# Attention over four images: q and k in DRAM by head, row, part and token, and value products one tile in a step

**Profiler page.** The page is one execution under the profiler, slowest core; times in us unless marked ns, Lnnn a source line. Parts: engine busy times, 40 slices in busy tenths (PEclk is TensorE's granted clock), DMA queues, the critical chain, the costliest instruction groups (busy, mean ns, idle before and its releaser), DMA issues.

```text
span 2452.7 us, 38237 instructions
## 1 busy us (share of the span) xinstructions
PE 1994.2 (81%) x14330; PEld 1117.9 (46%) x14330; DVE 1333.2 (54%) x2616; ACT 1183.0 (48%) x2287; POOL 723.5 (29%) x1046
## 2 busy tenths in 40 slices
PE   3888776877876688776878856639999999999998
PEld 2323322622322622232622213627776777777775
DVE  4766655885653887564687624813333433333332
ACT  2599783487873298774389953302121212212121
POOL 1255201545431355441345621431111111111111
PEclk8889987888987889887878887869999999999999
DMA  4454210174420155330053210072224223221221
GB/s 134 131 135 132 83 51 1 60 184 147 133 81 12 34 167 160 125 115 24 1 150 124 84 65 1 27 258 32 35 36 105 35 31 110 32 35 31 32 32 22
DMA packets 194547, 195.52 MB, mean 80 GB/s; under 512 B 123046, under 2 KB 158442, under 8 KB 194426
## 3 DMA queue, kind: packets, MB, share of 16 engines
q1 hardware_dynamic: 168314, 111.19, 16.7%
q0 software_dynamic: 24512, 78.04, 12.1%
q10 hardware_dynamic: 1600, 4.72, 0.6%
HBM read 83.51 MB, written 88.36 MB: 70 GB/s over the span
## 4 chain that ended last, share of the span: by engine, by line
PE 51%; DVE 16%; DMA 10%; ACT 10%; issue 7%; POOL 5%; SPq 2%; ACTq 0%; DVEq 0%; POOLq 0%
PE ps L1328 17%; PE ps L1343 15%; PE ps L1144 5%; ACT ps L892 5%; ACT E L900 4%; PE ps L1168 3%; DVE E L1721 3%; PE ps L1155 3%; PE ps L1090 2%; DVE mn L1593 2%; DVE st L1353 2%; PE ps L1083 2%; DMA at<-in_L_ffn_w_dram 2%; DMA tT<-xg_d 2%; DMA lrow_d<-LT 1%
## 5 line engine op out<-in xcount | busy, mean ns | idle before, releaser
L1593 DVE TENSOR_REDUCE mn<-ps 128x1 f32<-128x1024 f32 x384 | 467.6, 1219 | 170.5 <-PE ps L1155 166.9
L1018 ACT ACTIVATE h<-ps,b1T 128x256 f32<-128x256 f32 x408 | 171.4, 471 | 661.5 <-PE ps L1328 661.5
L900 ACT ACTIVATE E<-ps 128x1024 f32<-128x1024 f32 x384 | 395.8, 1031 | 144.4 <-PE ps L1168 140.0
L892 ACT ACTIVATE ps<-ps,mn 128x1024 f32<-128x1024 f32 x384 | 420.9, 1096 | 77.5 <-DVE mn L1593 77.5
L1328 PE MATMUL ps<-tT,w1s 128*128 128x256 f16 x3672 | 410.3, 274 | 46.5 <-DMA tT<-xg_d 46.5
L1328 PEld LDWEIGHTS ps<-tT,w1s 128*128 128x128 f16 x3672 | 361.0, 98 | 94.0 <-DMA tT<-xg_d 47.4
L1343 PE MATMUL ps<-w2s,h 128*128 128x384 f16 x2448 | 403.4, 326 | 0.0
L1168 PE MATMUL ps<-qs,ks 119*128 119x512 f16 x768 | 266.2, 432 | 124.7 <-ACT E L900 63.0
L1155 PE MATMUL ps<-ks,qs 96*128 96x512 f16 x768 | 262.3, 428 | 119.3 <-ACT ps L892 84.6
L1343 PEld LDWEIGHTS ps<-w2s,h 128*128 128x128 f16 x2448 | 239.5, 98 | 154.6
L840 POOL DMA_INDIRECT out_dram<-yo,meta x68 | 106.0, 1559 | 687.8 <-DVE yo L1786 626.5
(11 more groups left out here) (228 smaller groups left out, 2110.0 us busy)
## 6 DMA issues: line engine op xcount, KB each, us to landing
qk_d<-stg SPq DMA_DIRECT2D x72, 256.0 KB
at<-in_L_ffn_w_dram POOLq DMA_DIRECT2D x24, 768.0 KB, 6.4
w_d<-at POOLq DMA_DIRECT2D x48, 384.0 KB, 4.1
qs<-qk_d SPq DMA_DIRECT2D x48, 192.0 KB, 3.1
ks<-qk_d SPq DMA_DIRECT2D x48, 192.0 KB, 4.2
w1s<-w_d POOLq DMA_DIRECT2D x6, 1152.0 KB, 7.0
w2s<-w_d POOLq DMA_DIRECT2D x6, 1152.0 KB, 12.3
xb<-in_x_dram SPq DMA_DIRECT2D x4, 1536.0 KB, 8.6
```

What stands on the lines that cost most here:

```text
L892: nc.scalar.activation(scratch, scratch, ACT.Exp, bias=mn[r % 2][:, k:k + 1], scale=-1.0, accum_out=rsum[r % 2][:, k:k + 1]).then_inc(exps ...
L900: nc.scalar.activation(E[:, t, :], p2_slot.rearrange("p a n -> p (a n)"), ACT.Exp, scale=-1.0, accum_out=csum[:, t:t + 1]).then_inc(probs, 1)
L1018: last = nc.scalar.activation(h32[:, o, :], bank(q % 3)[:, (o % 2) * TT:(o % 2 + 1) * TT], ACT.Gelu, bias=b1T[:, e * FO + o:e * FO + o + 1 ...
L1593: nc.vector.tensor_reduce(mn[r % 2][:, k:k + 1], p1_slots[g % 2].rearrange("p a n -> p (a n)"), axis=AX.X, op=ALU.min).then_inc(maxima, 1)
```

**Old kernel.**

| | before |
|---|---|
| median of three runs | 2452.66 us (2444.36 to 2460.48) |
| profiled execution: its own time, its span | 2454.46 us, 2452.7 us |
| TensorE matmul busy | 1994.2 us (81%) |
| VectorE busy | 1333.2 us (54%) |
| ScalarE busy | 1183.0 us (48%) |
| GpSimd busy | 723.5 us (29%) |
| mean granted TensorE clock | 0.888 of full speed |
| chain that ended last | PE 51%, DVE 16%, DMA 10%, ACT 10%, issue 7% |

**Reference program.**

```python
qkv = x.reshape(B, N, C) @ W_qkv.T                   # B 4, N 1024, C 384
q, k, v = ...                                        # by head: (B, 12, N, 32)
attn = softmax(einsum('bhnd,bhmd->bhnm', q, k) * scale, axis=-1)
gw = q_all @ W_gp.T
oh = one_hot(argmax(gw, -1), 20)
G = einsum('bng,bmg->bnm', oh, oh)
attn = attn * Gh                                     # G for six heads, 1 - G for the others
attn = attn / (attn.sum(axis=2, keepdims=True) + 1e-08)
out = einsum('bhnm,bhmd->bhnd', attn, v)
return out @ W_proj.T
```

**Change tried.** q and k lie in DRAM as (head, channel row, part, token) instead of (head, part, channel row, token). The stores and loads follow. The value products of head r - 3, which went two tiles at a time in steps 7, 0, 2 and 3, go one tile at a time in steps 7 and 0 to 5, with the eighth tile also in step 5. The eviction moves from step 5 to step 6, and the store of a head from step 6 to step 7.

```diff
-        qk_d = dram("qk_d", (2, 2, NH, 3, HD, N), F16)
+        qk_d = dram("qk_d", (2, 2, NH, HD, 3, N), F16)
...
-                    sp.dma_start(qk_d[b % 2, qk, h0:h0 + 4, r], stg[part][:, j, :]).then_inc(staged[j % 3], 16)
+                    sp.dma_start(qk_d[b % 2, qk, h0:h0 + 4, :, r].rearrange("h d n -> (h d) n"), stg[part][:, j, :]
+                                 ).then_inc(staged[j % 3], 16)
...
-                    sp.dma_start(dst[0:3 * HD, :], qk_d[b % 2, qk, hh].rearrange("r d n -> (r d) n")
+                    sp.dma_start(dst[0:3 * HD, :], qk_d[b % 2, qk, hh].rearrange("d r n -> (d r) n")
                                  ).then_inc(head_loaded[par], 16)
...
-                        if k == 6 and in_group(r, 3):
+                        if k == 7 and in_group(r, 3):
                             store_head(r - 3)
...
-            def pvs(h, u):
-
-                pe.wait_ge(values_scaled, h * 2 + u // 2 + 1)
-                if u == 0 and h > 0:
+            def pvs(h, t):
+
+                pe.wait_ge(values_scaled, h * 2 + t // 4 + 1)
+                if t == 0 and h > 0:
 
                     pe.wait_ge(head_out, h)
-                for t in (2 * u, 2 * u + 1):
-                    quarters(vp[:, t, :], E[:, t, :], t == 0, t == NT - 1).then_inc(values_used, 1)
+                quarters(vp[:, t, :], E[:, t, :], t == 0, t == NT - 1).then_inc(values_used, 1)
...
                         if k == 7 and r >= LAG:
                             pvs(r - LAG, 0)
-                        if k in (0, 2, 3) and in_group(r, 3):
-                            pvs(r - 3, (0, 2, 3).index(k) + 1)
-                for u in range(1, 4):
-                    pvs(b * NH + NH - 1, u)
+                        if k < 6 and in_group(r, 3):
+                            pvs(r - 3, k + 1)
+                        if k == 5 and in_group(r, 3):
+                            pvs(r - 3, NT - 1)
+                for t in range(1, NT):
+                    pvs(b * NH + NH - 1, t)
...
-                        if k == 5 and in_group(r, 3):
+                        if k == 6 and in_group(r, 3):
                             evict(r - 3)
```

**Estimate beforehand.** The prediction took a chain between TensorE and ScalarE to bound the attention stage. From 2452.7 us it took 13 us for spread value products and 3 us for the layout, giving 2437 us, range 2408 to 2463.

**After the run.** Faster: a run takes 3.0% less time than it did.

The changed kernel takes 2377.8 us (median; 2376.5 to 2383.2) against 2455.0 us before it: 0.9695 of the time, 95% interval 0.9658 to 0.9732, some 75 us less. The forecast was 2437 us, range 2408 to 2463.

A forecast was written before the change was run, and what follows sets the result against it.

The forecast's parts named there:

- priced the layout at 3 us: Stores of q and k: evenly spaced rows may spread better over the DMA engines; 3 us counted as gain.
- the only wait on a store that the queue showed, 10.6 us: DRAM transfers of q and k: only the first load is seen to wait for a store, 10.6 us.
- later stores run two groups ahead of their use: Stores after the first load's: they run two groups ahead of their use; the layout gain counted was 3 us.
- The spread value products were priced at 13 us: Attention, half of the steps without projection: bursts cut into halves save 0.28 us a head, 13 us for 48 heads.
- where projections run beside the scores little is won: Attention steps with a projection: TensorE exceeds 2.13 us anyway; two steps cost 6.73 us before, 6.74 after.
- the 0.14 us of each two steps: Attention steps without projection: two steps cost 4.40 us before and 4.26 after spreading the value products.
- the floor that the prediction named: Attention step: ScalarE's two exponentials, 1096 and 1031 ns, take about 2.13 us.
- The way to the slower side: Last value product one step before eviction: VectorE stalls 0.5 us for each of 48 heads, about 2465 us; slower: 0.10.

**Why the prediction was wrong.**

The main cause of the measured outcome: the stores of q and k, 72 of 256 KB, ran on 4 of the 16 DMA engines and now run on all, because the new order in DRAM spaces the rows evenly, so that a store's destination is 128 rows instead of 4 heads by 32 rows. Between 44 and 56 us the kernel before moved 102 GB/s with 0.26 of the DMA engines busy and four packets under way at once, while no other engine worked; after, the same stores run at 370 to 395 GB/s with 16 or more packets under way. With the layout alone the kernel took 0.9805 of the time (0.9788 to 0.9821), some 48 of the 75 us; with that layout and an unused row behind each head, so that the store keeps a destination of 4 heads outermost, 0.9978 (0.9957 to 1.0000); with the old layout and one store for each head, 32 rows outermost, 0.9819 (0.9795 to 0.9843). The Trainium skill, in "DMA: Bandwidth & Descriptors", section "Why a DMA increments its semaphore by 16 and not by 1", says that the engines of a copy are the largest number up to 16 that divides the slowest dimension of both patterns; for 4 heads that is 4. These runs agree: 0.26 of the DMA engines with 4 outermost.

Where the prediction failed is above all one term: it priced the layout at 3 us, and it measured 48. It did ask whether the stores would spread better over the DMA engines, and took the only wait on a store that the queue showed, 10.6 us, as the most it could be. About 12 us did go there, since the first row minimum starts at 50.4 us instead of 62.5. The step behind it was that later stores run two groups ahead of their use, so nothing waits for them. That is true of q and k, and misses who else uses the four engines.

The logarithm rows of each head, 8 KB, go to DRAM and back with three steps to spare. Directly behind stores of q and k their way to DRAM took 5.8 to 11.6 us in seven places, with the layout alone 1.4 to 4.0, and their load back was slowed too. The products that need them stood still for 5.3, 6.3, 7.4, 8.9 and 14.5 us; for the last two the profile names no releaser, but they start 0.09 us after the load of the logarithms has landed. All in all TensorE's long idle times before a transposed score product were 56 us before and 9 with the layout alone. The wait was charged to the small transfer, not to the large one, and so it could not be found under the tensor that the change touches. The view of SP's waits had it: 146.5 us in 47 waits for the logarithm store, up to 11.2 us each, although most of these stores are back 1.4 us after their issue; with the layout alone it is 86.5 us in 41.

The spread value products were priced at 13 us. With the order alone the kernel took 0.9957 of the time (0.9935 to 0.9980), some 10 us; with the layout in place it is worth more, 19 us by the medians of 2396.6 and 2377.8 us and 27 by the ratios of 0.9805 and 0.9695. So 13 is near what the order brings alone and too low beside the fast stores, and where it came near there was luck in it, for the gain is not where the sum had it. From first row minimum to first row minimum, in one execution each with the layout alone and with both, 11 heads of images one, two and three take 213.1 and 206.9 us, 220.3 and 223.6, 219.6 and 219.4: where projections run beside the scores little is won, as forecast. The last image wins 6.2 us (181.9 and 175.7), and the three stretches between images (from the start of an image's last group of steps to the next image's first) win 10.5 together, which the sum did not have.

In heads without projections more is won than the 0.14 us of each two steps. Four heads of the last image, with the layout alone and then with both (busy times of TensorE, its weight loads, VectorE, ScalarE and GpSimd; granted clock; DMA share; GB/s):

```profile
1264.00:1336.50 72.50, 60.71 (x385) 15.91 (x386) 49.14 (x85) 68.79 (x133) 43.02 (x74) 0.85 0.35 113
```

```profile
1249.10:1316.80 67.70, 54.29 (x385) 12.84 (x384) 49.15 (x85) 67.70 (x134) 39.24 (x68) 1.00 0.38 120
```

A head takes 18.1 us and then 16.9, which is 8 x 2.11 us: ScalarE is busy without a gap, at the floor that the prediction named. The forecast's 0.14 us for two steps makes 0.56 of these 1.2 us. The rest was not in the sum. What differs beside it is the granted clock of TensorE: 0.85 in one, a mixture of its levels of 1.2 and 2.4 GHz, and 1.00 in the other. In the kernel before, in the same heads, the slow level shows like this:

```profile
1382.86 1.94 PE L1144 MATMUL ps<-E,vp 128*32 128x256 f32 x16
...
1384.73 1.03 PE L1155 MATMUL ps<-ks,qs 96*128 96x512 f16 x2
...
1385.56 1.06 PE L1168 MATMUL ps<-qs,ks 119*128 119x512 f16 x2
...
1386.66 1.02 ACT L900 ACTIVATE E<-ps 128x1024 f32<-128x1024 f32 x1 [1.38 <-PE ps L1168]
```

A burst of two tiles takes 1.94 us there instead of 1.07, a pair of score products 1.03 instead of 0.60, and ScalarE waits 1.38 us. TensorE had idle times of 0.4 to 0.6 us in the steps without a burst just ahead. With one tile in nearly every step the granted clock was 1.00 in these four heads, with either layout. That the even load is what holds it up is the likely reading; no run changed the clock by itself.

At the ends of images a part is lost, which the prediction did not see. GpSimd still prepares expert weights there; the load of finished heads waits for them at the head of SP's queue, and the last head's logarithms wait behind it, so TensorE stood still for 9.7 and 14.2 us, against 5.5 and 3.8 with the layout alone. With that load issued two groups later both stops are gone and the time is 0.9637 of the time before (0.9602 to 0.9673), at 2357.7 us.

The way to the slower side, a later eviction that stalls VectorE, was half seen: the eviction's waits for the value products grew from 32.2 to 80.0 us in all. In heads without projections VectorE has the time for it: in the four heads above it works 49.15 of 67.70 us while ScalarE has no gap. In the whole kernel a little of the effect is there: ScalarE's waits for the minima are 87.6 us, and 70.6 with the layout alone. The forecast's sum for that side, 0.5 us for each of 48 heads on top of 2437, comes to 2461 us, not 2465, and 2465 lies outside its own range.

**What to carry to other kernels.**

Price a slow bulk transfer by what queues behind it, above all small transfers with a short deadline, and not by the waits on the bulk transfer itself.

In a queue that issues in order, an entry that can wait long for another engine belongs behind the short ones that the critical path needs: moving one such load took the time from 0.9695 to 0.9637 of the kernel before. Its cost can grow when another stage gets faster, here from stops of 9.3 us to 23.8.

**What the runs showed of the hardware that was not expected.**

- A quarter of the DMA engines carried 102 GB/s, all of them 370 to 395 GB/s, for the same bytes from the same tile; a packet of 2 KB took 84 ns in the first case and 86 to 87 in the second. With the destination's outermost size of 4 the rate stayed at 102 GB/s under both layouts.
- A destination of 4 heads by 32 evenly spaced rows was stored as fast as one of 128 rows (share 0.85 and 0.87 between 44 and 56 us); one unused row behind each head brought it back to 0.26.
- The issuing queue slows too: three loads of the logarithm rows took SP 7.16 us to issue beside slow stores once, and 2.03 us at the same place of the changed kernel.
- Small transfers pay for it: 8 KB stored to DRAM directly behind such stores took 5.8 to 11.6 us until the next entry of the queue was issued, and 1.4 to 4.0 us behind the fast ones.
